# A small language-model tower: four plain gathers at the start, weights loaded in long rows, and the end bias added by accumulating DMAs

## What was changed

- The token bias and the small columns, two loads before, come in one load `head`, already spread over the 128 partitions on the host; so does `rows`. The two weight matrices lie on the host as each partition reads them, in long rows (8 KB a partition for `w1`, 2 KB for each of four parts of `w2`).
- The first four tiles are gathered plainly and their bias is added by VectorE, which no longer lays the bias of tiles 2 and 3.
- The end bias is added onto each quad of `E` by an accumulating DMA issued by GpSimd, after the last `inverse_deviation2`, where VectorE's `add_end` did it before.
- `O` and `X` are slices of one PSUM tensor. The warm-up matmuls of TensorE follow the first weight sums and go behind the gathers of tiles 0, 1 and 2, six each, where ten ran at the start.
- The order of the calls is new on GpSimd, ScalarE, VectorE and TensorE.

```diff
+PLAIN = 4
...
-        O = [ps("O0"), ps("O1")]
-        X = [ps("X0"), ps("X1")]
+        OX = ctx.enter_context(nc.psum_tensor("OX", [P, QT, 512], F32))
+        O = [OX[:, 0, :], OX[:, 1, :]]
+        X = [OX[:, 2, :], OX[:, 3, :]]
...
-            sp.dma_start(tok_bias_b[:, :], tok_bias.partition_broadcast(P)).then_inc(bias_in, 16)
-            sp.dma_start(col[:, :], cols).then_inc(cols_in, 16)
-            sp.dma_start(w1_f[:, :, :], w1_t.rearrange("(k p) n -> p k n", p=P)).then_inc(w1_in, 16)
+            sp.dma_start(head_b[:, :], head).then_inc(head_in, 16)
+            sp.dma_start(flat(w1_f), w1_l).then_inc(w1_in, 16)
             sp.dma_start(mat[:, :], mats).then_inc(mats_in, 16)
-
             sp.wait_ge(gathered[1], 16)
-            sp.dma_start(rows_b[:, :, :], rows.partition_broadcast(P)).then_inc(rows_in, 16)
+            sp.dma_start(rows_b[:, :], rows).then_inc(rows_in, 16)
...
             for i in range(W2_PARTS):
-                part = slice(i * KH // W2_PARTS, (i + 1) * KH // W2_PARTS)
-                sp.wait_ge(gathered[3 + i], 16)
-                sp.dma_start(w2_f[:, part, :], w2_t.rearrange("(k p) n -> p k n", p=P)[:, part, :]).then_inc(w2_in, 16)
+                sp.wait_ge(gathered[2 + i], 16)
+                sp.dma_start(part(flat(w2_f), i, W2_PARTS), part(w2_l, i, W2_PARTS)).then_inc(w2_in, 16)
...
-                    if t in (2, 3):
-                        pool.wait_ge(bias_laid_v, 1)
-                    elif t >= QT:
-                        pool.wait_ge(bias_laid_a, t // QT)
+                    if t >= PLAIN:
+                        pool.wait_ge(bias_laid, t // QT)
                     where = bass.IndirectOffsetOnAxis(ap=idx[:, t:t + 1], axis=0)
-                    if t < 2:
+                    if t < PLAIN:
...
+            def add_end(q):
+
+                pool.wait_ge(bias_done, 2)
+                pool.wait_ge(xn2_done, q + 1)
+                nc.gpsimd.dma_start(out=E[:, q * QT:(q + 1) * QT, :],
+                                    in_=end_bias_b[:, :].unsqueeze(1).broadcast_to([P, QT, D]),
+                                    accum_op=ALU.add).then_inc(end_added[q], 16)
...
-            gather(1); gather(3); gather(0); gather(4); gather(2); gather(5); gather(8); gather(7); gather(6)
-            gather(9); gather(10); gather(11); gather(12); gather(13); gather(14); gather(15)
+            gather(3); gather(0); gather(1); gather(2); gather(5); gather(4); gather(6); gather(7); gather(10)
+            gather(8); gather(9); gather(13); gather(11); gather(15); gather(12); gather(14)
             inverse_deviation2(0, 4); inverse_deviation2(4, 4); inverse_deviation2(8, 4); inverse_deviation2(12, 4)
-            square_mean(0); hidden_scales(0); square_mean(1); hidden_scales(1); square_mean(2); hidden_scales(2)
-            square_mean(3); hidden_scales(3)
+            add_end(0); add_end(1); add_end(2); add_end(3); square_mean(0); hidden_scales(0); square_mean(1)
+            hidden_scales(1); square_mean(2); hidden_scales(2); square_mean(3); hidden_scales(3)
...
-            softplus_of_a(); lay_bias(1); weight_sums(0); lay_bias(2); rough_deviation1(0, 2); rough_deviation1(2, 2)
+            lay_bias(1); lay_bias(2); softplus_of_a(); weight_sums(0); lay_bias(3); round_weights(0)
...
-            def add_end(q):
-
-                dve.wait_ge(bias_done, 2)
-                e = E[:, q * QT:(q + 1) * QT, :]
-                nc.vector.tensor_tensor(e, e, end_bias_b[:, :].unsqueeze(1).broadcast_to([P, QT, D]),
-                                        ALU.add).then_inc(end_added, 1)
-
             def finish(g, t):
 
                 dve.wait_ge(alpha_done, g + 1)
-                dve.wait_ge(end_added, g + 1)
+                dve.wait_ge(end_added[g], 16)
...
-            constants()
-
-            lay_bias(); attention_constants(); column_parts(); weight_scale(0); add_token_bias(0); add_token_bias(1)
-            stats1(0, 2); aggregate1(0, 2); stats1(2, 2); inverse_deviation1(0, 2); aggregate1(2, 2); stats1(4, 2)
+            constants(); column_parts(); attention_constants(); gains(); weight_scale(0); add_token_bias(0)
+            add_token_bias(1); add_token_bias(2); add_token_bias(3); stats1(0, 2); stats1(2, 2); aggregate1(0, 2)
...
-            def warm_up():
-
-                for _ in range(10):
+            def warm_up(tile, n):
+
+                pe.wait_ge(gathered[tile], 16)
+                for _ in range(n):
                     nc.tensor.matmul(T[0][:, 0:P], ones[:, :], ident[:, :], start=True, stop=True)
...
-            warm_up(); weight_sums(0); turn1(0); project(0); project(1); turn1(1); project(2); project(3); turn1(2)
-            attention_out(0); attention_out(1); hidden_shift(); weight_sums(1); turn1(3); project(4); project(5)
+            weight_sums(0); warm_up(0, 6); warm_up(1, 6); warm_up(2, 6); turn1(0); project(0); project(1)
+            weight_sums(1); turn1(1); hidden_shift(); project(2); project(3); attention_out(0); attention_out(1)
```

More of the change, by code:

```diff
@@ L52 @@
 NCOLS = COLS["gb"].stop
-HI_ACT = ((0, 0), (0, 4), (0, 5), (0, 1), (0, 2), (0, 3), (0, 6), (0, 7), (1, 0), (1, 1), (1, 2), (1, 3), (1, 5),
-          (1, 7), (1, 6), (1, 4), (2, 1), (2, 0), (2, 3), (2, 2), (2, 5), (2, 6), (2, 7), (2, 4), (3, 0), (3, 3),
-          (3, 2), (3, 1), (3, 5), (3, 4), (3, 7), (3, 6))
+HI_ACT = ((0, 0), (0, 4), (0, 1), (0, 2), (0, 3), (0, 5), (0, 6), (0, 7), (1, 0), (1, 3), (1, 2), (1, 1), (1, 5), (1,
+          4), (1, 7), (1, 6), (2, 0), (2, 1), (2, 3), (2, 5), (2, 4), (2, 2), (2, 6), (2, 7), (3, 0), (3, 2), (3, 4),
+          (3, 1), (3, 3), (3, 5), (3, 7), (3, 6))
 HI_DVE = ()
@@ L125, in pieces_to, with lm_tower @@
     return sum(p.unit.i <= u.i for p in PIECES)
-def lm_tower(nc, tokens, table, tok_bias, rows, cols, mats, w1_t, w2_t, out):
+def lm_tower(nc, tokens, table, head, rows, mats, w1_l, w2_l, out):
     with ExitStack() as ctx:
@@ L154, in lm_tower @@
         idx = sb("idx", [P, TILES], I32)
-        tok_bias_b = sb("tok_bias_b", [P, D])
-        rows_b = sb("rows_b", [P, 2, D])
-        bo_b, b2_b = rows_b[:, 0, :], rows_b[:, 1, :]
+        head_b = sb("head_b", [P, D + NCOLS])
+        tok_bias_b, col = head_b[:, 0:D], head_b[:, D:]
+        rows_b = sb("rows_b", [P, 2 * D])
+        bo_b, b2_b = rows_b[:, 0:D], rows_b[:, D:]
         colsum_b = sb("colsum_b", [P, D])
@@ L160, in lm_tower @@
         sums = sb("sums", [2 * PARTS, D])
-        col = sb("col", [P, NCOLS])
         col_rest = sb("col_rest", [P, PARTS, NCOLS])
@@ L252, in lm_tower @@
         SQ_PS = [bank_of(g, QT - 1)[:, 300:300 + QT] for g in range(QUADS - 1)] + [T[0][:, 0:QT]]
-        idx_in, bias_in, cols_in, w1_in = sem("idx_in"), sem("bias_in"), sem("cols_in"), sem("w1_in")
+        idx_in, head_in, w1_in = sem("idx_in"), sem("head_in"), sem("w1_in")
         mats_in, w2_in, rows_in = sem("mats_in"), sem("w2_in"), sem("rows_in")
-        bias_laid_v, bias_laid_a, parts_done, w2_done = (sem(k) for k in ("bias_laid_v", "bias_laid_a", "parts_done", "w2_done"))
+        bias_laid, parts_done, w2_done = (sem(k) for k in ("bias_laid", "parts_done", "w2_done"))
         gathered = [sem(f"gathered{t}") for t in range(TILES)]
@@ L279, in lm_tower @@
             sem(k) for k in ("y_ps", "h2_done", "st2_done", "mv2_done", "rs2_sum", "rs2_done", "xn2_done"))
-        end_added = sem("end_added")
+        end_added = [sem(f"end_added{q}") for q in range(QUADS)]
         x2_ps, x_hi_done, x_lo_done = (sem(k) for k in ("x2_ps", "x_hi_done", "x_lo_done"))
@@ L287, in lm_tower @@
         SQ_STEPS = 3
-        W2_PARTS = 4
+        W1_PARTS, W2_PARTS = 1, 4
         block = ctx.enter_context(nc.Block())
@@ L489, in softplus_of_a @@
             def softplus_of_a():
-                act.wait_ge(cols_in, 16)
+                act.wait_ge(head_in, 16)
                 nc.scalar.activation(a_soft[:, :], a_col, ACT.Abs).then_inc(prep_a, 1)
@@ L497, in lay_bias @@
             def lay_bias(q):
-                act.wait_ge(bias_in, 16)
+                act.wait_ge(head_in, 16)
                 nc.scalar.copy(E[:, q * QT:(q + 1) * QT, :],
-                               tok_bias_b[:, :].unsqueeze(1).broadcast_to([P, QT, D])).then_inc(bias_laid_a, 1)
+                               tok_bias_b[:, :].unsqueeze(1).broadcast_to([P, QT, D])).then_inc(bias_laid, 1)
             def weight_sums(i):
                 w, arrived = ((w1_f, w1_in), (w2_f, w2_in))[i]
-                act.wait_ge(arrived, 16 if i == 0 else 16 * W2_PARTS)
+                act.wait_ge(arrived, 16 * (W1_PARTS, W2_PARTS)[i])
                 aside = gf[:, i * KH // 2:(i + 1) * KH // 2, :].rearrange("p a b -> p (a b)")
@@ L534, in _ @@
[L534 to L548, removed]
@@ L549, in _ @@
-            square(3, 2); square(3, 4); gelu(3, 6); high_hidden(3, 4); gelu(3, 7); high_hidden(3, 7)
-            high_hidden(3, 6); square(3, 6)
+            lay_bias(1); lay_bias(2); softplus_of_a(); weight_sums(0); lay_bias(3); round_weights(0)
```

(88 more changed lines are left out.)

55 lines of the change are left out of this document (3 added, 52 removed).

## The program it belongs to

```python
h = take(tok_weight.T, tokens) + tok_bias            # (2048, 256) per core

n = layernorm(h)                                     # a state-space layer
A = -softplus(A_log)
B = n @ WB.T + bB;  delta = softplus(n @ Wd.T + bd)
dA = exp(A * delta);  dB = (dA - 1) / (A + EPS) * B
Ct = shifted cumprod(dA);  s = cumsum(dB / (Ct + EPS))
h = h + (Ct * Ct * s) @ Wo.T + bo

f = layernorm(layernorm(h)) * ln1_g + ln1_b          # a feed-forward layer, hidden 1024
f = gelu(f @ ternary(w1).T + b1)
f = layernorm(f) * ln2_g + ln2_b
h = h + f @ ternary(w2).T + b2
# ternary(w) = clip(round(w / s), -1, 1) * s,  s = max(mean(|w|), 1e-5)
```

## The kernel as it stood

| what | kernel before |
|---|---|
| median of 3 executions | 151.31 us (150.3 to 151.87) |
| span of the profiled execution, slowest core | 149.7 us |
| spans of the eight cores | 145.3 to 149.7 us |
| TensorE matmuls busy | 110.1 us (74%) |
| VectorE busy | 122.2 us (82%) |
| ScalarE busy | 108.2 us (72%) |
| GpSimd busy | 43.9 us (29%) |
| transfer engines, two queues of data | 12.2% and 9.8% of the span |

### One profiled run, no edit

How to read it: one execution, slowest core, us unless ns; L and a number is a source line. 1 busy time by engine, 2 the same in 40 slices (tenths; PEclk the granted TensorE clock), 3 DMA queues, 4 the chain that set the end, 5 groups by cost and what they waited for, 6 DMA issues and landing times.

```text
span 149.7 us, 2097 instructions; the slowest of 8 cores (145.3 to 149.7 us)
## 1 busy us (share of the span) xinstructions
PE 110.1 (74%) x628; PEld 73.3 (49%) x628; DVE 122.2 (82%) x332; ACT 108.2 (72%) x166; POOL 43.9 (29%) x48
## 2 busy tenths in 40 slices
PE   6501007704989928969999999998899999999900
PEld 6401006404747223413455666865478676968800
DVE  4051489999989869999288979997999999999991
ACT  3047157689997799996989998899599897964000
POOL 6068888985000300003000050006070003052050
PEclk9965555585796895556999999999999999999995
DMA  0498997655000000000000000000000000450036
GB/s 12 96 347 134 183 167 121 117 73 78 15 4 0 2 0 0 0 0 0 0 0 0 4 0 0 0 4 2 2 2 0 4 0 0 140 145 0 0 125 156
DMA packets 6347, 7.24 MB, mean 48 GB/s; under 512 B 768, under 2 KB 5760, under 8 KB 6336
## 3 DMA queue, kind: packets, MB, share of 16 engines
q1 hardware_dynamic: 4224, 5.01, 12.2%
q0 software_dynamic: 2112, 2.10, 9.8%
HBM read 5.00 MB, written 2.10 MB: 47 GB/s over the span
## 4 chain that ended last, share of the span: by engine, by line
DVE 33%; PE 18%; ACT 18%; issue 11%; DMA 8%; POOL 7%; DVEq 1%; SPq 1%; POOLq 0%; ACTq 0%
DVE u_lo L733 9%; DVE acc L749 6%; PE X L1000 6%; DMA col<-cols 4%; PE H L1031 4%; PE T L956 4%; DMA E<-table,idx 4%; DVE E L790 3%; POOL rs L351 2%; POOL s_rs L365 2%; DVE st L577 2%; DVE xn L614 2%; DVE xn L620 2%; ACT u_hi L477 1%; PE X L1016 1%
## 5 line engine op out<-in xcount | busy, mean ns | idle before, releaser
L468 ACT ACTIVATE gf<-H,b_eff,gelu_scale 128x512 f32<-128x512 f32 x32 | 24.3, 776 | 5.8 <-PE H L1031 5.4
L1031 PE MATMUL H<-x_hi,t 128*128 128x512 f16 x64 | 25.8, 403 | 1.2 <-ACT gf L468 1.2
L1031 PE MATMUL H<-x_lo,t 128*128 128x512 f16 x64 | 25.8, 403 | 0.0
L341 POOL DMA_INDIRECT E<-table,idx x14 | 22.9, 1636 | 7.9 <-DVE E L796 4.4
L956 PE MATMUL T<-ident,xn 128*128 128x128 f32 x64 | 10.9, 326 | 19.1 <-DVE xn L614 16.3
L733 DVE SCALAR_TENSOR_TENSOR u_lo<-gf,g_s,u_hi 128x512 f16<-128x512 f32 x32 | 23.2, 742 | 0.0
L477 ACT ACTIVATE u_hi<-gf,g_s 128x512 f16<-128x512 f32 x32 | 21.7, 720 | 0.3
L348 POOL TENSOR_SCALAR rs<-mv 128x4 f32<-128x4 f32 x4 | 2.0, 494 | 59.8 <-DVE mv L582 59.8
L956 PEld LDWEIGHTS T<-ident,xn 128*128 128x128 f32 x64 | 8.9, 167 | 21.6 <-DVE xn L614 17.1
L487 ACT ACTIVATE sq<-gf 128x1024 f32<-128x1024 f32 x16 | 16.5, 1052 | 0.2
L1063 PE MATMUL O<-t,u_hi 128*128 128x258 f16 x64 | 15.0, 274 | 0.0
(11 more groups left out here) (156 smaller groups left out, 248.3 us busy)
## 6 DMA issues: line engine op xcount, KB each, us to landing
out<-E SPq DMA_DIRECT2D x3, 512.0 KB, 3.6
sq<-w_t SPq DMA_DIRECT2D x1, 1024.0 KB, 8.9
acc<-w_t SPq DMA_DIRECT2D x4, 256.0 KB, 4.4
mat<-mats SPq DMA_DIRECT2D x1, 384.0 KB, 9.7
E<-table,idx POOLq DMA_INDIRECT x16, 4.8
rows_b<-rows SPq DMA_DIRECT2D x1, 256.0 KB, 5.0
out<-E SPq DMA_DIRECT2D x1, 256.0 KB, 2.9
out<-E SPq DMA_DIRECT2D x2, 128.0 KB, 2.7
```

Of the source, the lines that this page charges most:

```text
L341: nc.gpsimd.indirect_dma_start(out=E[:, t, :], out_offset=None, in_=table, in_offset=where, compute_op=ALU.add).then_inc(gathered[t], 16)
L468: nc.scalar.activation(gf[:, m, :], H[m % 2][:, :], ACT.Gelu, scale=gelu_scale[:, :], bias=b1_eff[:, m:m + 1]).then_inc(gelu_done, 1)
L1031: last = nc.tensor.matmul(H[m % 2][:, :], t1[:, k, m * P:(m + 1) * P], x[:, g % 2, k, :], start=(k == 0 and x is x_hi), stop=(k == KD - 1 ...
```

## Forecast, written ahead of the run

It took the wait for the first transfers, then a nearly full VectorE, as the bounds. The opening's 4 us and VectorE's 3.6 us make 7.6 us, less 1.5 us leaves 6 us: 145.3 us, range 141.5 to 150.5 us.

## Measured

The kernel now needs 5.4% less time.

| | before | after |
|---|---|---|
| median | 151.31 us (150.3 to 151.87, 5 runs) | 143.23 us (142.12 to 144.14, 5 runs) |
| ratio | 1 | 0.9464, 95% interval 0.9416 to 0.9513 |
| span of the profiled execution, slowest core | 149.7 us | 140.4 us |
| TensorE, VectorE, ScalarE, GpSimd busy | 110.1, 122.2, 108.2, 43.9 us | 108.9, 119.2, 106.4, 50.1 us |

The kernel is 8.1 us (5.4%) faster, against a forecast of 6 us. In both profiled executions one die's cores took over 1% longer than the other's (medians 149.2 and 147.3 us before, 139.9 and 138.2 us after), so their spans are not the times of the first row, and sizes are taken from the medians.

A forecast was written before the change was run, and what follows sets the result against it.

The forecast's parts named there:

- The opening: Four plain first gathers spare GpSimd's 4.4 us wait for the bias copy, against 0.8 us more VectorE additions: 4 us gained.
- 3.6 us freed on VectorE: At the end four bias additions of 1.22 us leave VectorE, the last partly hidden: about 3.6 us of engine time freed.
- The orders and GpSimd's issues: New call orders and GpSimd's extra 6 us of issue for the four accumulating DMAs give back about 1.5 us.
- The other side: Four accumulating transfers land slowly, issues delay the first four tiles' scales: 8 us lost, 152 us; slower by over 1%: 0.08.

## Afterwards

### Why the direction was right and the sum was not made of the right terms

**Main cause.** TensorE sets the time from the first product of the feed-forward layer's hidden part (the first hidden product) to its last product. The change lets it start that stretch 4.8 us sooner (56.9 us against 61.7 us in the slowest profiled cores) and takes away two stops within it, of 1.2 and 1.0 us; the stretch up to the last square sums is 3.9 us shorter, in part because eight products (1.8 us at the lower clock) were moved ahead of it. Taken apart on the chip, the new opening alone gave 3.5 us (147.8 us against 151.3 us), the end bias by DMAs alone 1.0 us (150.2 us), both together 4.6 us (146.7 us), and the rest of the change, which is the new call orders and `O` and `X` in one tensor, the other 3.5 us. Of these, 2.3 us are in the orders behind the first hidden products, as the changed kernel with the later calls in the old order took 145.5 us.

**The opening, forecast 4 us: right in size, 3.5 us measured.** The mechanism was that plain gathers need no bias laid in advance, so that GpSimd no longer idles 4.4 us. The last gather of the first four tiles was issued 6.2 us sooner (7.17 us against 13.32 us), and the forecast had not counted that about 1.8 us of it come from the order of the gathers, as one of a later tile stood ahead of it before. The first transposes came only 2.8 us sooner in the changed kernel, since VectorE does the weight scale ahead of the bias additions and the clip of the first weight matrix (1.19 us) ahead of the normalisation. So more was won at the gathers than forecast, and less of it was kept on VectorE; that the size came out near is in part luck. The opening also loads the bias sooner (VectorE waits for it until 4.57 us, against 7.13 us before) and `w1` too (ScalarE's sum over it starts at 9.43 us against 11.12 us); what plain gathers give without these loads was not tried. What the run with the new opening alone does show is that an early start is carried to the end: the first hidden product came 4.0 us sooner (57.7 us) and the stretch behind it took 78.5 us against 78.3 us.

**3.6 us freed on VectorE: wrong, the term was about 1 us.** The step that failed was to read VectorE's "29.55 of 30 us busy" between 110 and 140 us as the limit; in the same stretch TensorE was busy 30.00 of 30 us. With the four additions put back into the changed kernel, 4.9 us of VectorE, it took 144.25 us against 143.23 us. In the stretch that holds three of them TensorE needed 25.4 us for the same 194 products that had taken 24.4 us: VectorE had 2.2 us of slack there in the changed kernel, which took up most of the 3.65 us of these additions. A nearly full engine whose work can slide need not be the one that sets the end. The Trainium skill, page "Perfetto Trace Analysis", section "Identifying the Most-Contended Engine", says that the most-contended engine is the one of highest occupancy, and to optimise it first; by that rule it would be VectorE here, busy 82% against 74% for TensorE's matmuls, and the measurement decides against it. The same section adds that TensorE's matmul busy share is no good measure of how near it is to its limit. This case's trace agrees. In the changed kernel the granted clock was 0.51 (near the lower level of 1.2 GHz) from 57.0 to 63.9 us and 1.00 (2.4 GHz) from there to 70 us. TensorE was busy the whole time in both, but hidden products started 0.43 us apart in the first stretch and 0.21 us apart in the second:

```profile
57.00:63.90 6.90, 6.90 (x16) 2.65 (x15) 6.64 (x17) 4.37 (x6) 0.00 (x0) 0.51 0.00 0
63.90:70.00 6.10, 6.09 (x27) 2.90 (x26) 4.51 (x13) 5.79 (x9) 1.54 (x2) 1.00 0.00 0
```

**The orders and GpSimd's issues, forecast as 1.5 us given back: wrong in sign.** The issues took 1.6 us each, near the 1.5 us assumed. The orders, with the single tensor for `O` and `X`, gained 3.5 us. Of the larger part, two stops of TensorE can be named: with the later calls in the old order it waited 1.4 us for ScalarE's gelu and 0.9 us for VectorE to normalise the last quad. Those stops are gone in the profiled core of the new order, where ScalarE does two more gelus ahead of its first high part, and VectorE the residual and the statistics of the third quad ahead of most low parts of the first. Which single call does it was not tried.

**The other side, slow transfers that hold up the scales: did not come.** The four DMAs ran from 88 to 104 us and the finishing steps needed them from 106.9 us on. In the kernel before with the DMAs alone the first scales came 0.65 us later, in a core that was 0.7 us behind from its first transposes on. The forecast's own sum for this case, 152 us, left out the 1.5 us that it gives back elsewhere; with it, 8 us lost on top of 145.3 us make 153.3 us.

**The sum.** The forecast of 145.3 us came out 2.1 us too high, from 0.5 us too much for the opening, 2.6 us too much for VectorE and 5 us too little for the orders. That it came so near is luck: two terms missed by 3.1 us together one way and the third by 5 us the other, and the rest is rounding.

**The clock is not separated.** Within one execution of the kernel before, core 0 took 145.3 us at a mean granted clock of 0.923 and core 3 took 149.7 us at 0.837; but core 6 took 146.1 us at 0.845, so the mean clock alone does not tell the span. Between 55 and 70 us the profiled core of before was granted 0.55 on average and that of the changed kernel 0.77. In the kernel with the new opening alone a group of four hidden products took 1.89 us at the lower level (1.2 GHz) and 0.97 us at the higher (2.4 GHz). Among cores of nearly the same mean clock, 0.92, the span went from 145.3 us before to 142.4 and 143.4 us with the opening alone and 137.9 and 138.5 us in the changed kernel, some 7 us in all. So most of the gain is there at an equal mean clock; how much of the rest belongs to the clock wasn't tried by a run of its own. The fall of the clock in the opening cost nothing that could be measured: with the old warm-up it fell to 0.50 between 10 and 20 us in a core, and the kernel took 142.6 us against 143.2 us.

### What to carry to other kernels

Before counting freed time on a busy engine, look whether another engine is as full in the same stretch, and put the work back to see what it costs: here 4.9 us of work on an engine busy 85% of the time cost 1.0 us. To compare two kernels, take the start of the same product in both; a count of products in a fixed window also changes with their sizes. Here a gain at the start reached the end because the engine that sets the pace started sooner, and microseconds freed elsewhere counted for about a fourth. When the order of calls changes with the change, cost it on its own: here it was worth about as much as the new opening.

### What the runs showed of the hardware that was not expected

Four accumulating DMAs of 512 KB each, from one part of on-chip memory onto another, kept all 16 transfer engines full for 13 us here. The transfers between 90 and 104 us of the changed kernel (packets and bytes, then the queue's megabytes and its share of the engines' time, then the issues):

```profile
DMA packets 2098, 2.11 MB, mean 151 GB/s; under 512 B 64, under 2 KB 2095, under 8 KB 2095
...
q0 software_dynamic: 2095, 2.08, 105.2%
...
E<-end_bias_b POOLq DMA_DIRECT2D x3, 512.0 KB, 12.0
```

The stores of the output, of the same 512 KB, landed in 3.3 us; these took 11.3 us at the median, as the four share the transfer engines. The Trainium skill, page "DMA: Bandwidth & Descriptors", section "Anatomy of one DMA — SWDGE (gpsimd) path", fits 2.0 us plus the bytes over 436,000 per us; an estimate from it for one such transfer alone is 3.2 us, and for four that share one fixed part 6.8 us. The trace has about 13 us for the four, so the accumulating ones moved at about 160 GB/s here. No other transfer of size was due then: in the kernel before the transfer engines' share between 70 and 110 us was 0.01. During them VectorE was busy 12.82 of 13 us from 91 to 104 us and ScalarE 13.00, and VectorE's low parts took 744 ns each on average, as against 745 ns between 106 and 130 us, so they were not slowed:

```profile
91.00:104.00 13.00, 12.86 (x91) 8.96 (x90) 12.82 (x21) 13.00 (x20) 5.76 (x6) 1.00 1.05 149
```
